# Layer 0's later passes placed between layer 1's in a recommender tower

**Profile.** One profiled execution on the slowest core, in us unless ns is written; L12 is line 12 of the kernel. 1 busy time (PEld: TensorE's weight loads), 2 busy tenths in 40 slices (PEclk: granted clock), 3 DMA queues, 4 the chain that ended last, 5 costly groups with the idle time before them and its releaser, 6 DMA issues.

```text
span 420.0 us, 6039 instructions; the slowest of 8 cores (409.7 to 420.0 us)
## 1 busy us (share of the span) xinstructions
PE 364.1 (87%) x2406; PEld 357.5 (85%) x2406; DVE 348.9 (83%) x218; ACT 218.6 (52%) x510; POOL 108.2 (26%) x76
## 2 busy tenths in 40 slices
PE   0086696796999999979999999999999999999991
PEld 0076686696999899879999999999999999999980
DVE  1262778799799999998999999999999999999610
ACT  2132355463366565544566557376666767566520
POOL 5886379299100209110209000000000000000000
PEclk9986996987899999969999999999999999999996
DMA  4768889985728380789384554799564572810000
GB/s 108 187 146 211 224 239 242 235 234 152 195 52 220 93 221 26 185 238 224 92 217 127 162 178 103 175 211 220 160 162 135 126 212 51 229 31 0 2 2 0
DMA packets 23941, 63.27 MB, mean 151 GB/s; under 512 B 7143, under 2 KB 12811, under 8 KB 23809
## 3 DMA queue, kind: packets, MB, share of 16 engines
q1 hardware_dynamic: 20995, 59.90, 54.5%
q10 hardware_dynamic: 2150, 2.67, 2.2%
q0 software_dynamic: 768, 0.32, 0.9%
HBM read 60.70 MB, written 2.17 MB: 150 GB/s over the span
## 4 chain that ended last, share of the span: by engine, by line
PE 49%; DVE 22%; DMA 10%; POOL 9%; issue 5%; SPq 1%; ACT 1%; ACTq 0%; DVEq 0%
PE mix L674 47%; DVE z L598 12%; DVE z_lo L604 9%; DMA factors<-x_rows 6%; POOL gathered L417 5%; POOL activated L436 3%; DMA gathered<-table,table_rows 2%; DMA x_rows<-gathered 2%; PE mix L692 1%; PE mix L722 1%; POOL mixed L439 1%; POOL w_split L445 1%; DMA all_ids<-ids 1%; DVE copied L610 1%; SPq L292 0%
## 5 line engine op out<-in xcount | busy, mean ns | idle before, releaser
L674 PE MATMUL mix<-w_split,z_hi 126*128 126x400 f32 (+4 forms) x1166 | 231.0, 349 | 24.9 <-ACT z_hi L478 21.1
L674 PEld LDWEIGHTS mix<-w_split,z_hi 126*128 126x128 f32 (+2 forms) x1166 | 207.7, 196 | 25.3 <-issue 21.1
L598 DVE TENSOR_TENSOR z<-factors,other 126x1792 f32<-126x1792 f32 (+5 forms) x91 | 168.9, 1856 | 37.9 <-DMA factors<-x_rows 24.7
L478 ACT ACTIVATE z_hi<-z 126x1792 fp32r<-126x1792 f32 (+5 forms) x91 | 136.8, 1503 | 120.3 <-DVE z L598 120.3
L604 DVE TENSOR_TENSOR z_lo<-z,z_hi 126x1792 fp32r<-126x1792 f32 (+5 forms) x91 | 170.5, 1875 | 0.0
L674 PEld LDWEIGHTS mix<-w_split,z_lo 126*128 126x128 f32 (+2 forms) x1104 | 141.4, 199 | 22.1 <-DVE z_lo L604 21.9
L674 PE MATMUL mix<-w_split,z_lo 126*128 126x200 f32 (+2 forms) x1104 | 143.6, 281 | 18.2 <-DVE z_lo L604 18.2
L445 POOL TENSOR_TENSOR w_split<-late_raw,w_split 126x1400 fp32r<-126x1400 f32 (+2 forms) x5 | 32.3, 6462 | 92.3 <-ACT w_split L471 92.3
L523 ACT ACTIVATE mix<-mix,bias 100x32 f32<-100x32 f32 x176 | 45.1, 258 | 0.1
L486 ACT ACTIVATE copied<-mix 128x400 f32<-128x400 f32 x24 | 12.1, 506 | 53.6 <-PE mix L674 41.0
L436 POOL TENSOR_TENSOR activated<-activated 100x128 f32<-100x128 f32 (+3 forms) x32 | 33.7, 1052 | 20.5 <-ACT activated L490 18.6
(11 more groups left out here) (20 smaller groups left out, 24.0 us busy)
## 6 DMA issues: line engine op xcount, KB each, us to landing
factors<-x_rows SPq DMA_DIRECT2D x16, 882.0 KB
factors<-x_rows SPq DMA_DIRECT2D x16, 756.0 KB
factors<-x_rows SPq DMA_DIRECT2D x16, 640.0 KB, 12.5
factors<-x_rows SPq DMA_DIRECT2D x6, 819.0 KB
other<-hidden_rows SPq DMA_DIRECT2D x16, 252.0 KB
other<-hidden_rows SPq DMA_DIRECT2D x16, 128.0 KB, 10.2
hidden_rows<-activated ACTq DMA_DIRECT2D x16, 100.0 KB
raw<-w SPq DMA_DIRECT2D x2, 689.1 KB
```

What stands on the lines that cost most here:

```text
L478: act.activation(z_hi[k % Z_SLOTS][area(k)], z[k % Z_SLOTS][area(k)], ACT.Copy).then_inc(hi_made, 1)
L598: dve.tensor_tensor(z[k % Z_SLOTS][rows, tiles], factors[slot][rows, i:i + tiles.stop], other[slot][rows, j, :].unsqueeze(1).to_broadcast( ...
L674: mm = pe.matmul(place[:, b, 0:(splits.stop - splits.start) * MIX], part[k % Z_SLOTS][rows, i, P * b:P * (b + 1)], w[layer][rows, first + ...
```

**Timings so far.**

| | before |
|---|---|
| median time (us) | 421.67 |
| profiled execution's own time (us) | 421.82 |
| its span on the slowest core (us) | 420.0 |
| spans of the 8 cores (us) | 409.7 to 420.0 |
| PE busy | 364.1 us, 87% |
| DVE busy | 348.9 us, 83% |
| ACT busy | 218.6 us, 52% |
| POOL busy | 108.2 us, 26% |
| bytes moved | 63.27 MB |

**Computes.**

```python
e = stack([tbl_f[ids[:, f]] for f in range(39)], axis=1)       # 512 x 39 x 32
hidden = x = e
for i in range(3):
    z = einsum('bmd,bnd->bmnd', x, hidden).reshape(B, -1, D)
    cur = relu(einsum('bcd,co->bod', z, Ws[i]) + bs[i][None, :, None])   # 200 outputs
    if i != 2:
        hidden, direct = cur[:, :100], cur[:, 100:]
    else:
        direct = cur
    finals.append(direct)
z = sum(concatenate(finals, axis=1), axis=-1)                  # 512 x 400
h = concatenate([z, dense_ctx], axis=1)
h = maximum(h @ W_top1 + b_top1, 0)
h = maximum(h @ W_top2 + b_top2, 0)
y = h @ W_top3
```

**Change tried.** Four passes of layer 0 run first; from there on, passes of layer 1 and the remaining passes of layer 0 alternate, and layer 2 follows. Layer 0's inputs have five buffers of their own (pairs, x_own) beside the two of layers 1 and 2 (fields, hidden). Rows of x are stored one or two chunks ahead of their loads, and layer 1's first inputs and the pieces of W1 are spread among them in SP's queue. Each of W1 and W2 has a raw buffer for the whole layer; W2 is loaded and split in the last three passes of layer 1. All low parts of the weights and layer 0's sums are made by DVE (one reduction a pass in place of five steps), and POOL only gathers. The split weights lie as two planes, the low part first, and the field rows of a pass of layer 1 or 2 are loaded ahead of the wait for its hidden rows.

```diff
-PASSES = [(layer, c) for layer in range(LAYERS) for c in range(CHUNKS)]
+LEAD = 4
+PASSES = [(0, c) for c in range(LEAD)]
+for chunk in range(CHUNKS):
+    PASSES.append((1, chunk))
+    if chunk + LEAD < CHUNKS:
+        PASSES.append((0, chunk + LEAD))
+PASSES += [(2, c) for c in range(CHUNKS)]
...
-INPUT_SLOTS = 2
-SHARES = 2
+GRID_SLOTS = 2
+PAIR_SLOTS = 5
...
-LOAD_BEHIND = {3: 0, 5: 1, 6: 2, 7: 3}
-HI_BEHIND = {2: 4, 6: 0, 8: 1, 10: 2, 11: 3}
-DVE_LO_BEHIND = {6: 0, 8: 1, 10: 2}
-POOL_LO_BEHIND = {2: 4, 7: 3}
+SPLIT_BEHIND = {4 + n: FIRST_PIECE[1] + n for n in range(LAYER_PIECES)}
+W2_PASSES = [PASS_OF[1, CHUNKS - 3], PASS_OF[1, CHUNKS - 2], PASS_OF[1, CHUNKS - 1]]
+SPLIT_BEHIND |= {FIRST_UNIT[W2_PASSES[n // 2]] + 2 + 2 * (n % 2): FIRST_PIECE[2] + n for n in range(LAYER_PIECES)}
...
+            def load_grid(g):
+                if g >= GRID_SLOTS:
+                    sp.wait_ge(products_made, END_UNIT[GRID_PASSES[g - GRID_SLOTS]])
+                load_fields(g, 0, 0, UNIT, 0)
+                wait_stored(g)
+                load_hidden(g, 0, 0)
+                load_fields(g, 0, UNIT, FIELD_TILES[0] - UNIT, 1)
+                load_hidden(g, 1, 2)
+                load_fields(g, 1, 0, FIELD_TILES[1], 2)
+
+            sp.dma_start(all_ids[0:GATHER], ids).then_inc(ids_loaded, 16)
+            load_mirror(sp, W0_PIECES - 1)
+            store_x(0)
+            load_pairs(0)
+            store_x(1)
+            store_x(2)
+            load_pairs(1)
+            store_x(3)
+            load_pairs(2)
+            store_x(4)
+            load_raw(sp, FIRST_PIECE[1])
+            load_pairs(3)
+            store_x(5)
+            load_fields(0, 0, 0, UNIT, 0)
+            store_x(6)
+            load_raw(sp, FIRST_PIECE[1] + 1)
+            store_x(7)
+            wait_stored(0)
+            load_hidden(0, 0, 0)
+            load_fields(0, 0, UNIT, FIELD_TILES[0] - UNIT, 1)
+            load_raw(sp, FIRST_PIECE[1] + 2)
+            load_raw(sp, FIRST_PIECE[1] + 3)
+            load_hidden(0, 1, 2)
+            load_fields(0, 1, 0, FIELD_TILES[1], 2)
+            load_raw(sp, FIRST_PIECE[1] + 4)
...
-            for c in range(GATHERED_FIRST):
+            for c in range(CHUNKS):
                 gather(c)
-
-            def sum_direct(p):
...
+            def sum_direct(p):
+                c = PASSES[p][1]
+                dve.wait_ge(passes_activated, p + 1)
+                dve.tensor_reduce(mixed[0:HIDDEN, 0, CHUNK_BATCH * c:CHUNK_BATCH * (c + 1)],
+                                  activated[p % ACTIVATED_SLOTS][0:HIDDEN, 1].rearrange("p (b d) -> p b d", d=DIM),
+                                  axis=AXIS.X, op=ALU.add).then_inc(layer0_summed, 1)
...
-                if k in DVE_LO_BEHIND:
-                    split_lo(W0_PIECES + DVE_LO_BEHIND[k])
+                if ends_pass(k - TURNED_AFTER - 1) and PASSES[UNITS[k - TURNED_AFTER - 1][0]][0] == 0:
+                    sum_direct(UNITS[k - TURNED_AFTER - 1][0])
+                if k in SPLIT_BEHIND:
+                    split_lo(SPLIT_BEHIND[k])
```

More of the change, by code:

```diff
@@ L68 @@
 TILES_OF = [PARTNER_TILES, sum(GRID_TILES), sum(GRID_TILES)]
-PASSES = [(layer, c) for layer in range(LAYERS) for c in range(CHUNKS)]
+LEAD = 4
[5 more added lines that the diff above has]
+PASSES += [(2, c) for c in range(CHUNKS)]
 LAST = len(PASSES) - 1
-FIRST_OF = [layer * CHUNKS for layer in range(LAYERS)]
+PASS_OF = {pass_: p for p, pass_ in enumerate(PASSES)}
+GRID_PASSES = [p for p, (layer, _) in enumerate(PASSES) if layer > 0]
 HALVED = (0, 1, LAST)
@@ L119 @@
 DIRECT = [{1: 0}, {1: 1}, {0: 2, 1: 3}]
-SUM_STEPS = DIM.bit_length() - 1
 SUMS_AT_ONCE = 4
 TURNED_AFTER = 3
-PIECES = [(layer, first, count) for layer in range(LAYERS) for first, count in units_of(FIRST_OF[layer])]
+LO, HI = 0, 1
+PIECES = [(layer, first, count) for layer in range(LAYERS) for first, count in units_of(PASS_OF[layer, 0])]
+W0_PIECES = len(units_of(0))
 LAYER_PIECES = len(layer_units(1))
-W0_PIECES = len(units_of(0))
-EARLY_PIECES = W0_PIECES + LAYER_PIECES
-LOAD_BEHIND = {3: 0, 5: 1, 6: 2, 7: 3}
-HI_BEHIND = {2: 4, 6: 0, 8: 1, 10: 2, 11: 3}
-DVE_LO_BEHIND = {6: 0, 8: 1, 10: 2}
-POOL_LO_BEHIND = {2: 4, 7: 3}
-LATE_PASS = {FIRST_OF[1] + 2 + n: EARLY_PIECES + n for n in range(LAYER_PIECES)}
-LATE_AT = {FIRST_UNIT[p] + 2: n for p, n in LATE_PASS.items()}
-PARTS = (0, 1, LAYER_PIECES - 1)
-PART_DMAS = (2, 1, 2)
[L144 to L162, removed]
+FIRST_PIECE = [0, W0_PIECES, W0_PIECES + LAYER_PIECES]
+assert PASSES[0] == (0, 0) and PASS_OF[1, 0] not in HALVED and PASS_OF[2, 0] not in HALVED
+SPLIT_BEHIND = {4 + n: FIRST_PIECE[1] + n for n in range(LAYER_PIECES)}
+W2_PASSES = [PASS_OF[1, CHUNKS - 3], PASS_OF[1, CHUNKS - 2], PASS_OF[1, CHUNKS - 1]]
+SPLIT_BEHIND |= {FIRST_UNIT[W2_PASSES[n // 2]] + 2 + 2 * (n % 2): FIRST_PIECE[2] + n for n in range(LAYER_PIECES)}
+W2_BEHIND = {W2_PASSES[0]: (0, 1), W2_PASSES[1]: (2, 3), W2_PASSES[2]: (4,)}
+PARTS = {0: 0, 1: 1, LAYER_PIECES - 1: 2}
+PART_DMAS = (2, 1, 2)
 def tower(nc, table, context_t, ids, identity, w0, w0_mirror, w1, w2, biases,
@@ L191, in tower @@
             y = sb(place, "y", [P, 1])
-        w += [sb(whole, "w1_split", [P, TILES_OF[1], 2, MIX], F32R)]
         with ExitStack() as place:
-            raw = [sb(place, f"raw{n}", [P, UNIT, MIX]) for n in range(EARLY_PIECES)]
-            mirror = [sb(place, f"mirror{n}", [P, UNIT, MIX]) for n in range(W0_PIECES)]
-        w += [sb(whole, "w2_split", [P, TILES_OF[2], 2, MIX], F32R)]
+            raw += [sb(place, "w1_raw", [P, 2, TILES_OF[1], MIX])]
+        w += [sb(whole, "w1_split", [P, 2, TILES_OF[1], MIX], F32R)]
+        with ExitStack() as place:
+            pairs = [sb(place, f"pairs{s}", [P, PARTNER_TILES, CHUNK]) for s in range(PAIR_SLOTS)]
+            x_own = [sb(place, f"x_own{s}", [P, CHUNK]) for s in range(PAIR_SLOTS)]
+            mirror = sb(place, "mirror", [P, PARTNER_TILES, MIX])
+        with ExitStack() as place:
+            raw += [sb(place, "w2_raw", [P, 2, TILES_OF[2], MIX])]
+        w += [sb(whole, "w2_split", [P, 2, TILES_OF[2], MIX], F32R)]
         mixed = sb(whole, "mixed", [P, 4, OWN])
@@ L204, in tower @@
         gathered = sb(whole, "gathered", [P, CHUNKS, GATHERS, DIM])
-        factors = [sb(whole, f"factors{s}", [P, sum(FIELD_TILES), CHUNK]) for s in range(INPUT_SLOTS)]
-        other = [sb(whole, f"other{s}", [P, sum(HIDDEN_TILES), CHUNK]) for s in range(INPUT_SLOTS)]
+        fields = [sb(whole, f"fields{s}", [P, sum(FIELD_TILES), CHUNK]) for s in range(GRID_SLOTS)]
+        hidden = [sb(whole, f"hidden{s}", [P, sum(HIDDEN_TILES), CHUNK]) for s in range(GRID_SLOTS)]
         with ExitStack() as place:
@@ L229, in tower @@
         small_loaded, context_loaded = sem("small_loaded"), sem("context_loaded")
[L230 removed]
+        raw_loaded = [sem(f"raw_loaded{n}") for n in range(len(PIECES))]
         mirror_loaded = [sem(f"mirror_loaded{n}") for n in range(W0_PIECES)]
         w0_folded = sem("w0_folded")
[L233 removed]
         w_hi_made = [sem(f"w_hi_made{n}") for n in range(len(PIECES))]
         w_lo_made = [sem(f"w_lo_made{n}") for n in range(len(PIECES))]
[L237 to L238 removed]
+        pairs_loaded = [[sem(f"pairs_loaded{s}_{part}") for part in range(2)] for s in range(PAIR_SLOTS)]
+        grid_loaded = [[sem(f"grid_loaded{s}_{part}") for part in range(3)] for s in range(GRID_SLOTS)]
         products_made, hi_made, lo_made = sem("products_made"), sem("hi_made"), sem("lo_made")
@@ L241, in tower @@
         passes_copied, totals_made, passes_turned = sem("passes_copied"), sem("totals_made"), sem("passes_turned")
-        passes_activated, results_read = sem("passes_activated"), sem("results_read")
-        halves_added, layer0_summed = sem("halves_added"), sem("layer0_summed")
+        passes_activated, layer0_summed = sem("passes_activated"), sem("layer0_summed")
+        results_read = [sem(f"results_read{s}") for s in range(BANK_SLOTS)]
         last_relu, last_relu_dve, last_summed = sem("last_relu"), sem("last_relu_dve"), sem("last_summed")
@@ L255, in area, with piece_raw, piece_half, load_raw @@
             return rows_of(PASSES[p][0], first), slice(0, count)
-        def piece_area(n):
+        def piece_raw(n):
             layer, first, count = PIECES[n]
-            return rows_of(layer, first), slice(0, count)
-        def piece_weights(n):
+            return raw[layer][rows_of(layer, first), LO, first:first + count]
+        def piece_half(n, half):
             layer, first, count = PIECES[n]
[L263 to L270, removed]
+            return w[layer][rows_of(layer, first), half, first:first + count]
         def ends_pass(k):
             return k >= 0 and k + 1 in END_UNIT
-        def load_early(engine, n):
-            engine.dma_start(raw[n][piece_area(n)], piece_source(n)).then_inc(raw_loaded[n], 16)
+        def load_raw(engine, n):
+            layer, first, count = PIECES[n]
```

(195 more changed lines are left out.)

30 lines of the change are left out of this document (7 added, 23 removed).

**Predicted.** PE and DVE were taken as nearly full once layer 1 runs, with the loss ahead of it. Layer 1's start, remainder, moved passes and DVE's work, less POOL's return: 58 + 317.8 + 20 + 7 + 2 - 5 = 399.8 us; range 387 to 412.

**Outcome.** Run time went down by 2.7%.

The changed kernel takes 408.5 us (407.85 to 408.8) beside 420.26 us for the kernel before: a ratio of 0.9728, with a 95% interval of 0.9685 to 0.9771. It is faster, inside the range that was given, but by about half of the gain that was forecast. The profiled execution took 408.8 us; its span is 406.0 us on the slowest core.

What follows compares the result with a forecast made beforehand.

Steps and rivals of the forecast that it cites:

- the supposed loss ahead of it: Before layer 1: its first matmuls start at 102.2 us, though eight layer 0 passes are only 37 us of PE work.
- the remainder 317.8 us: From layer 1's start to the kernel's end before the change: 420.0 - 102.2 = 317.8 us, carried into the forecast unchanged.
- Layer 1 starts at 54 us, with 4 us for weight pieces: Layer 1's start after the change: 54 us, plus 4 us for weight pieces arriving during that pass, so 58 us.
- chunk 7's gathers and a load of 12 us: Path to layer 1's hidden rows: eight chunks gathered by 41 us, then 1 us, then a load of 12 us.
- The four moved passes: Layer 0's remaining four passes, placed among layer 1's where DMA is half idle: 4 * 5 us, 20 us added.
- 9 us more to do: DVE takes over POOL's work: W2's split, 7 us with waits, and eight layer 0 sums, 2 us together.
- 5 us back from POOL: In layer 1, POOL's splits of 6.5 us each no longer run beside DVE: estimated 5 us back.

**Why the prediction was right in its range and wrong in its reason.**

**The main cause.** The kernel became faster because POOL no longer does tensor work while DVE runs; the new order of the passes brought no gain that can be told from noise. With the old order and old loads kept, and only the layer 0 sums and the low parts of the weights moved from POOL to DVE, the kernel took 407.83 us (0.9701 of the time before), the full change 408.5 us (0.9728). With the changed kernel's layer 0 put wholly first again it took 407.66 us. With W2's five low parts put back on POOL in the changed kernel it took 415.15 us.

**Layer 1's start was read wrongly.** The prediction took 102.2 us, the start of a piece of PE's work in the chain of waits, for layer 1's first matmuls. PE's timeline shows layer 1's first matmuls at 85.25 us and, at 102.19 us, its fourth unit after a wait of 3.84 us for a low part of W1 on POOL. A chain breaks its pieces at waits, not at the boundaries of a stage; the rows of the operand (117 for layer 0, 126 for layer 1) would have told. This put 17 us of layer 1 itself into the supposed loss ahead of it, and made the remainder 317.8 us where it was 334.75 us.

**"Layer 1 starts at 54 us, with 4 us for weight pieces" failed by 7.7 us.** It started at 65.70 us, and on another path than chunk 7's gathers and a load of 12 us. In the chain of waits after the change SP stands until layer 0's first hidden rows are stored, at 50.06 us, and W1's third piece, issued behind their load, lands at 63.53 us:

```profile
43.77 6.30 DMA hidden_rows<-activated
...
51.78 11.75 DMA w_raw<-w
```

The hidden rows came near the forecast 54 us: layer 1's first product began at 55.42 us. But DVE took the fourth layer 0 pass's z_lo only behind that product, so PE was with that pass until 62.4 us, and then it stood 3.31 us for ACT, which had waited 4.38 us for that third piece. The prediction had a term for the second of these only. Together with the first error, the start came 19.6 us earlier and not 44 us.

**The four moved passes were sized about rightly.** The four passes of layer 0 that now stand among layer 1's cost 4 * 4.54 = 18.2 us there (20 forecast). But with the start only 19.6 us earlier nothing was left over. The loss at the start belongs to the first passes in either order: up to layer 1's start DVE waited 24.7 us for inputs before the change, 20.8 us after it (15.4 for pairs, 5.4 for hidden rows), and 23.2 us in the changed kernel with layer 0 put first again (21.1 and 2.1). Moving passes away moves their work, not those waits. In the changed kernel the first product of layer 1 waits for the hidden rows, and loading W1's third piece and more field rows ahead of them made the kernel slower, 412.16 us.

**POOL's cost was the term that was mis-sized.** The forecast gave DVE 9 us more to do and 5 us back from POOL, a net loss of 4 us. From layer 1's true start to the end the kernel took 334.75 us before and 340.3 us after; less the 18.2 us moved in, that is a net gain of 12.6 us. It has two halves.

The first is a late delivery. With only the layer 0 sums and W1's low parts moved to DVE in the old order, the kernel took 414.56 us, and layer 1's first pass 20.05 us instead of 25.05 us. Before, POOL began W1's fourth low part only at 99.43 us, behind the seventh of its layer 0 sums; PE stood 3.84 us for it, and the next 24 matmuls ran in 6.28 us where the same shapes had taken 3.93 us at 90.47 us, as the granted clock was 0.50 from 102 to 106 us, the lower of its two levels (1.2 GHz).

The second is DVE held up. Six instructions of DVE in layer 1 were 15.7 us too long before, each beside a split on POOL (5.03 us instead of 2.02 us), and none is after. Not all of that reached PE: five of them, 13.1 us too long together, lie in layer 1's later seven passes, which took 9.5 us more than undisturbed ones. With W2's low parts moved to DVE as well, the old order took 407.83 us, 6.7 us less again. The 6.5 us a piece of POOL's splits in the page before was POOL's busy time; what mattered was how long DVE stood, which the mean of DVE's own shape, layer against layer, already showed (z_lo of 126x1792: 2.77 us from 102 to 180 us, 2.02 us from 260 to 400 us).

The Trainium skill, "SBUF — State Buffer", says in "Who interferes with whom" that a DVE instruction with two SBUF inputs contends with a GpSimd instruction that reads SBUF, and in "SBUF: two separate sides" that whichever of the two starts first has the shared ports for the whole instruction while the other is blocked. The trace agrees: the split that POOL began at 177.25 us ended at 180.58 us, and the z_lo that DVE began at 177.43 us ended at 182.46 us, 1.88 us behind that, about its own length of 2.02 us.

**PE's clock made a part of it worse.** With PE's idle time of 2.37 us up to 182.5 us, the granted clock fell to its lower level (0.50 from 184 to 188 us), and 12 wide matmuls took 3.99 us where 12 of the same shape had taken 2.44 us earlier in that pass. The stretch, then the next one (columns: width, busy and count of PE, PEld, DVE, ACT, POOL, clock, DMA share, GB/s):

```profile
182.00:190.00 8.00, 7.48 (x32) 7.45 (x32) 6.96 (x5) 2.97 (x2) 0.00 (x0) 0.57 0.93 248
190.00:200.00 10.00, 10.00 (x71) 10.00 (x70) 8.97 (x6) 4.71 (x5) 0.00 (x0) 1.00 0.88 206
```

That pass, with one DVE instruction 3.0 us too long, took 24.4 us, 5.7 us more than the 18.65 us of an undisturbed one.

So the time fell into the range by luck, as the errors nearly cancel: 399.8 us, and 17 us for the start misread, 7.7 us for the start that came later, less 1.8 us on the moved passes and 16.6 us on POOL and DVE, make 406 us, the span. The forecast was summed from spans; the profiled time is 2.8 us above its span.

**What to carry to other kernels.**

Where DVE runs without a pause on instructions with two inputs, an elementwise instruction on POOL is not free: five of about 3 us cost this kernel 6.7 us, and DVE does the same pieces in 1.44 us each. Look for it by comparing the mean of one shape on DVE in stretches with and without POOL, before giving the credit to anything else. Reordering passes gained nothing here, since the waits for inputs at the start stayed with whichever passes ran first; and a stage's start is read from its first operand, not from the chain.

**What the runs showed that was not expected.**

POOL loses too when DVE holds on: with DVE running back to back, single splits on POOL show spans of 11.41 us before, and 15.03 us with W2's low parts alone left on POOL in the old order, where others of the same shape show about 3 us; POOL's spans are rough, but each of them ends 1.6 to 1.9 us ahead of the end of a long DVE instruction. The sums show it too: the first four steps of one took 2.39 us at 74.25 us, where DVE stood idle for the second half, and 7.18 us at 90.61 us, beside a DVE without a pause, which delayed the low part that PE then waited for. And a layer 0 sum that took POOL five steps, about 1 us each (1.05 us a step, 1.00 us for the last), takes DVE 0.41 us as one reduction (mean of the instructions in each trace).
